# Attention of layer 0: TensorE's products with values ahead of the projections, its transposes of the probabilities behind them

## The chip, the cores and the metric

The kernel runs on one core of a Trainium2 chip. The metric is the device time of one execution, in microseconds (us); the time given for a kernel is the median of its runs.

## The reference

The whole kernel is a small transformer: image patches and text are joined to 16 batch elements of 165 tokens with 256 features, followed by layer 0 (attention, then a mixture of 8 experts) and layer 1 (another attention, another mixture of experts). The change lies in layer 0's attention alone. Cut to that, with the head size `HD` of 16 and `NH` of 16 heads:

```python
h = h + _L0_attn_ref(_layernorm(h, axis=-1), wq, wk_a, wk_b, wv_a, wv_b, wo)

def _L0_attn_ref(x, wq, wk_a, wk_b, wv_a, wv_b, wo):
    q = (x @ wq.T).reshape(b, s, NH, HD).transpose(0, 2, 1, 3)
    k = (x @ wk_a.T @ wk_b.T).reshape(b, s, NH, HD).transpose(0, 2, 1, 3)
    v = (x @ wv_a.T @ wv_b.T).reshape(b, s, NH, HD).transpose(0, 2, 1, 3)
    q = _apply_decoupled_rope(q, cosf, sinf, DROPE)
    k = _apply_decoupled_rope(k, cosf, sinf, DROPE)
    scores = jnp.einsum('bhqd,bhkd->bhqk', q, k) / np.float32(np.sqrt(HD))
    attn = jax.nn.softmax(scores, axis=-1)
    out = jnp.einsum('bhqk,bhkd->bhqd', attn, v)
    out = out.transpose(0, 2, 1, 3).reshape(b, s, NH * HD)
    return out @ wo.T
```

All data is float32. The rotation of queries and keys depends on the head alone, and is folded into the weights ahead of this stage. The product with `wo` belongs to the next stage.

## The kernel before

The program is a chain of stages, each a block with one instruction stream per engine; between two stages all engines meet. The stage of the change is `attend0` (L694). It works through the batch elements one after the other: one *step* is one batch element `t` (16 in all). `turns` (L725) writes step 0 and step 15 out and puts the 14 between into a loop of 7 passes with two steps each.

A step handles the 16 heads as 8 *units* `u` of two heads, and the units in 4 *slots* `d` of two units (2d and 2d+1). Of the 165 tokens, 128 are the main part and 37 the remainder, so a unit has three score blocks: main queries of either head, and the remainder queries of both.

TensorE's groups in a slot, with their lines:

- `scores(t, n, d)` (L772, products L780 and L783): queries by keys for both units, into PSUM banks `ST` + u % 4. It waits for `pT_sb`, VectorE's copies of the transposed probabilities of two slots earlier, since those lie in the same banks.
- `turn_probs(t, d)` (L786, transposes L791 and L795): the probabilities of a slot are turned, the main rows back into the unit's own score bank, the remainder rows of both units into the one bank `TR`. It waits for `exps_done` of each unit and, ahead of L795, for `pTr_sb`.
- one of `project_latents`, `project_q`, `project_k_and_v` (L744, L752, L761) for batch element t + 1, in slots 0, 1 and 2. Slot 3 has none.
- `weigh_values(t, n, d)` (L799, products L808, L811, L815): the transposed probabilities by the values and by ones (which gives the sums of the softmax), all slots into the one PSUM bank `O`. It waits for `o_sb` (the copies out of that bank, of the slot before), for `pT_sb` and for `pTr_sb`.

The other engines have an order written out by hand too, and the change leaves it alone:

- VectorE (`step`, L892): for each unit the negated maxima of the scores (L896, after `s_ready`), and behind them `keep_probs` of the unit two earlier (L884, copies L886 and L888, after `pT_ready`). After slot 2 it keeps the next keys (L863), after slot 3 the next values (L871 to L873), after slots 0 and 2 it scales finished outputs (L879, L881).
- ScalarE (`step`, L979): in a slot first `keep_out` (L969, four copies L975 and L976, after `o_ready`), for the values' group that TensorE made in the slot before; then the three exponentials of the even unit (L993, after `max_ready`), `keep_rem_probs` (L964, copy L966, after `pTr_ready`), the three exponentials of the odd unit, and in slots 0 and 1 `keep_latents` (L956, L957) and `keep_q` (L962).
- POOL splits queries and keys by head (L930, L938) once in a step.

The probabilities of slot d are thus turned in slot d + 1 and multiplied with the values in slot d + 2. The ends of these waits are counted by semaphores, which are raised by the last instruction of a group.

Of the kernel before, what the change touches and what calls it, by code (L numbers as in the profile page):

```python
# [693 lines left out]
def attend0(nc, sem, m):  # L694

    with ExitStack() as ctx:
# [25 lines left out]
        NS = NU // 2  # L722
# [10 lines left out]
        with nc.Block() as block:  # L733
# [9 lines left out]
            def _(pe):  # L743
                def project_latents(t, first=False):  # L744
                    if not first:
                        pe.wait_ge(k_sb, t)
                    for c in range(DK):
                        last = pe.matmul(ps[:, KB, 0:SEQ], m.wlat[:, c, :], m.xT[:, c, bass.ds(t * SEQ, SEQ)],
                                         start=(c == 0), stop=(c == DK - 1))
                    last.then_inc(lat_ps, 1)  # L750

                def project_q(t, first=False):  # L752
                    if not first:
                        pe.wait_ge(v_sb, t)
                    for n in range(DK):
                        for c in range(DK):
                            last = pe.matmul(ps[:, QB, n * SEQ:(n + 1) * SEQ], m.wq[:, c, n * 128:(n + 1) * 128],
                                             m.xT[:, c, bass.ds(t * SEQ, SEQ)], start=(c == 0), stop=(c == DK - 1))
                    last.then_inc(q_ps, 1)

                def project_k_and_v(t):  # L761
                    pe.wait_ge(lat_sb, t + 1)
                    pe.wait_ge(q_sb, t + 1)
                    keys = lambda n: pe.matmul(ps[:, KB, n * SEQ:(n + 1) * SEQ], m.wkb[0:LAT, n * 128:(n + 1) * 128],
                                               lat[0:LAT, :], start=True, stop=True)
                    keys(0)
                    pe.matmul(ps[:, QB, 0:D], lat[LAT:128, 0:MAIN], m.wvb[LAT:128, :], start=True, stop=True)
                    keys(1).then_inc(k_ps, 1)
                    pe.matmul(ps[0:3 * REM, QB, D:2 * D], lat3[LAT:128].rearrange("p t r -> p (t r)"),
                              m.wvb[LAT:128, :], start=True, stop=True).then_inc(v_ps, 1)  # L770

                def scores(t, n, d):  # L772
                    if d == 0:
                        pe.wait_ge(kd_ready, t + 1)
                        pe.wait_ge(qd_ready, t + 1)
                    pe.wait_ge(pT_sb, t * NU + 2 * d + 2)
                    both = [(u, u // 4, slice(32 * (u % 4), 32 * (u % 4) + 32)) for u in (2 * d, 2 * d + 1)]
                    for ab in range(2):
                        for u, c, rows in both:
                            pe.matmul(ps[:, ST + u % 4, ab * SEQ:(ab + 1) * SEQ], q[rows, n, c, 0:MAIN],  # L780
                                      kd[rows, n, c, ab, :], start=True, stop=True)
                    for u, c, rows in both:
                        pe.matmul(ps[:, ST + u % 4, 2 * SEQ:3 * SEQ], qd[rows, n, c].rearrange("p a t -> p (a t)"),  # L783
                                  k[rows, n, c, :], start=True, stop=True).then_inc(s_ready, 1)

                def turn_probs(t, d):  # L786

                    for u in (2 * d, 2 * d + 1):
                        pe.wait_ge(exps_done, t * NU + u + 1)
                        for s in range(3):  # L790
                            last = pe.transpose(ps[:, ST + u % 4, s * 128:(s + 1) * 128], p[:, u % 4, 0:MAIN, s], m.ident[:])  # L791
                        last.then_inc(pT_ready, 1)
                    pe.wait_ge(pTr_sb, t * NS + d + 1)
                    for u in (2 * d, 2 * d + 1):
                        last = pe.transpose(ps[0:3 * REM, TR, u % 2 * 128:(u % 2 + 1) * 128],  # L795
                                            p[:, u % 4, MAIN:SEQ, :].rearrange("p t s -> p (t s)"), m.ident[:])
                    last.then_inc(pTr_ready, 1)

                def weigh_values(t, n, d):  # L799
                    if d == 0:  # L800
                        pe.wait_ge(v_sb, t + 1)
                    pe.wait_ge(o_sb, t * NS + d + 1)
                    pe.wait_ge(pT_sb, t * NU + 2 * d + 6)
                    pe.wait_ge(pTr_sb, t * NS + d + 2)
                    both = [(u, slice(64 * (u % 2), 64 * (u % 2) + VW)) for u in (2 * d, 2 * d + 1)]
                    for ab in range(2):
                        for u, rows in both:
                            pe.matmul(ps[rows, O, 0:SEQ], v[:, n, u, ab, :], pT[:, u % 4, ab, :],  # L808
                                      start=(ab == 0), stop=False, skip_group_check=True)
                    for u, rows in both:  # L810
                        pe.matmul(ps[rows, O, 0:MAIN], vr[:, n, u, 0, :], pTr[:, u % 4, :],  # L811
                                  start=False, stop=True, skip_group_check=True)
                    for ab in range(2):
                        for u, rows in both:
                            last = pe.matmul(ps[rows, O, MAIN:SEQ], vr[:, n, u, 1 + ab, :],  # L815
                                             pTr[:, u % 4, ab * REM_B:ab * REM_B + REM],
                                             start=False, stop=(ab == 1), skip_group_check=True)
                    last.then_inc(o_ready, 1)

                def step(t, n, first, last):  # L820
                    for d in range(NS):
                        scores(t, n, d)
                        if d >= 1:
                            turn_probs(t, d - 1)
                        elif not first:
                            turn_probs(t - 1, NS - 1)
                        if not last:
                            if d == 0:
                                project_latents(t + 1)
                            if d == 1:  # L830
                                project_q(t + 1)
                            if d == 2:
                                project_k_and_v(t + 1)
                        if d >= 2:
                            weigh_values(t, n, d - 2)
                        elif not first:
                            weigh_values(t - 1, 1 - n, d + 2)

                project_latents(0, True)
                project_q(0, True)  # L840
                project_k_and_v(0)
                turns(pe, step)
                turn_probs(B - 1, NS - 1)
                weigh_values(B - 1, 1, NS - 2)
# [1742 lines left out]
```

## Time and profile before

| | |
|---|---|
| median of 3 runs | 1023.09 us (1022.65 to 1023.53) |
| profiled execution, its own time | 1020.06 us |
| its span, first to last instruction | 1018.3 us |
| mean granted clock of TensorE, share of full speed | 0.889 |
| busy over the span: TensorE products | 852.7 us, 84% |
| busy: TensorE weight loads (PEld) | 726.1 us, 71% |
| busy: VectorE (DVE) | 683.9 us, 67% |
| busy: ScalarE (ACT) | 572.4 us, 56% |
| busy: GpSimd (POOL) | 242.6 us, 24% |
| layer 0's attention | 51.0 to 323.3 us of the span |

The shares over the span mix stages with different limits, so they say little of one stage. The attention of layer 0 has to be read from its own stretch. In the timeline, neighbouring instructions of one line are merged into one row: it shows when the first started, how long it was until the last ended, and how many there were (for TensorE one product in the code is two instructions where it is float32 of few rows). The end of a row can lie behind the start of the engine's next one, since instructions overlap in its pipeline; the distance between two starts is then what a group costs its engine.

### The profile page before, as it was taken

To read this page: it belongs to the slowest core of one execution; us is meant where nothing else is said; L and a number is where in the kernel's file an instruction comes from. 1 tells how busy PE (TensorE), PEld (TensorE's weight loads), DVE (VectorE), ACT (ScalarE), POOL (GpSimd) and SP (SyncE) were. 2 spreads that over 40 slices of the span, in tenths; PEclk is the share of its full clock that TensorE was granted. 3 is DMA by queue.
4 is the path that set the end of the run, shared out by engine and by line. 5 is a ranking of instruction groups with operands and counts; after the bars stand their busy time and mean duration, and the time that the engine had idled before them with its cause. 6 is when DMAs were issued, how large, how long until landed. Compare 5 with 4: busy or idle time off the path is not lost. (4 is left out here: it accounts for less than half of the span.)

```text
span 1018.3 us, 18973 instructions
## 1 busy us (share of the span) xinstructions
PE 852.7 (84%) x6148; PEld 726.1 (71%) x6149; DVE 683.9 (67%) x1622; ACT 572.4 (56%) x1490; POOL 242.6 (24%) x243
## 2 busy tenths in 40 slices
PE   7589999999997943999999975958741299999995
PEld 5478888888886832888888863734741279988885
DVE  6668888888786653767676733479647566666762
ACT  4749898898985623455555533451520355556661
POOL 1211111101110011333333320046020225545422
PEclk9879999999999956999999996978555589999998
DMA  9294000000000644556565617300620135555511
GB/s 329 71 267 172 0 0 0 0 0 0 0 1 12 172 88 150 189 169 192 158 203 160 201 21 189 149 1 1 179 88 0 28 120 131 128 129 127 127 21 21
DMA packets 72548, 101.71 MB, mean 100 GB/s; under 512 B 13320, under 2 KB 59945, under 8 KB 72201
## 3 DMA queue, kind: packets, MB, share of 16 engines
q1 hardware_dynamic: 60761, 85.10, 26.3%
q0 software_dynamic: 11520, 15.88, 8.6%
q8 instruction: 22, 0.36, 0.1%
q10 hardware_dynamic: 224, 0.20, 0.1%
q14 instruction: 21, 0.17, 0.1%
HBM read 81.52 MB, written 21.87 MB: 102 GB/s over the span
## 5 line engine op out<-in xcount | busy, mean ns | idle before, releaser
L993 ACT ACTIVATE probs<-psum,neg_max 128x165 f32<-128x165 f32 x384 | 139.6, 484 | 24.8 <-DVE neg_max L896 24.0
L1605 ACT ACTIVATE e_hT<-psum,b1T 128x128 f32<-128x128 f32 x224 | 61.0, 383 | 98.2 <-PE psum L1557 98.2
L896 DVE TENSOR_REDUCE neg_max<-psum 128x3 f32<-128x495 f32 x128 | 85.4, 668 | 42.4 <-PE psum L783 40.5
L1567 PE MATMUL psum<-w,e_hT 128*128 x448 | 101.4, 379 | 1.1 <-ACT e_hT L1605 1.1
L2398 PE MATMUL psum<-e_xT,e_w_parts 128*128 128x512 f32 x384 | 93.3, 402 | 2.1 <-DVE e_xT L2465 2.1
L2411 PE MATMUL psum<-e_w_parts,e_hT_high 128*128 128x256 f32 x512 | 94.0, 284 | 0.0
L1549 PE MATMUL psum<-w_split,e_xT 128*128 128x512 f32 x336 | 85.6, 404 | 7.4 <-DVE e_xT L1637 5.0
L1567 PEld LDWEIGHTS psum<-w,e_hT 128*128 128x128 f32 x448 | 83.0, 190 | 11.5 <-issue 1.3
L2436 ACT ACTIVATE e_h<-psum,e_b1T 128x512 f32<-128x512 f32 x64 | 44.1, 689 | 82.2 <-PE psum L2398 75.7
L2398 PEld LDWEIGHTS psum<-e_xT,e_w_parts 128*128 128x128 f32 x384 | 73.3, 193 | 19.7 <-issue 2.5
L2411 PEld LDWEIGHTS psum<-e_w_parts,e_hT_high 128*128 128x128 f32 x512 | 80.3, 192 | 0.0
L2358 POOL DMA_INDIRECT out<-xT,row x32 | 54.9, 1717 | 105.7 <-DVE xT L2487 103.5
L1681 POOL DMA_INDIRECT h<-e_y,row_to x28 | 44.4, 1587 | 148.4 <-DVE e_y L1653 148.4
L1643 DVE COPY e_u<-psum 128x512 f32<-128x512 f32 x56 | 38.7, 691 | 56.5 <-PE psum L1549 56.5
L1549 PEld LDWEIGHTS psum<-w_split,e_xT 128*128 128x128 f32 x336 | 62.1, 192 | 20.2 <-DVE e_xT L1637 5.4
L1253 DVE TENSOR_TENSOR w_split<-w_raw,w_split 128x1024 fp32r<-128x1024 f32 x56 | 65.8, 1217 | 12.7 <-ACT w_split L1246 12.7
L2411 PE MATMUL psum<-e_w_parts,e_hT_low 128*128 128x256 f32 x256 | 72.4, 283 | 0.0
L2473 DVE TENSOR_TENSOR e_hT_low<-e_h,e_hT_high 128x512 fp32r<-128x512 f32 x64 | 44.3, 692 | 39.1 <-ACT e_hT_high L2437 37.4
L791 PE MATMUL psum<-ident,probs 128*128 128x128 f32 x384 | 62.3, 298 | 0.5 <-ACT probs L993 0.5
L791 PEld LDWEIGHTS psum<-ident,probs 128*128 128x128 f32 x384 | 49.7, 201 | 12.2 <-issue 11.3
L780 PE MATMUL psum<-k_by_parity,q 32*128 32x165 f32 x512 | 54.5, 330 | 4.5 <-POOL k_by_parity L938 3.7
L1246 ACT CAST w_split<-w_raw 128x1024 fp32r<-128x1024 f32 x56 | 56.9, 1093 | 0.0
(309 smaller groups left out, 1906.2 us busy)
## 6 DMA issues: line engine op xcount, KB each, us to landing
w_raw<-in_w SPq DMA_DIRECT2D x28, 1024.0 KB, 4.9
expert_w<-in_w SPq DMA_DIRECT2D x16, 1024.0 KB, 7.4
w<-in_w SPq DMA_DIRECT2D x8, 1024.0 KB, 11.3
h<-h SPq DMA_DIRECT2D x4, 720.0 KB, 7.8
h<-h SPq DMA_DIRECT2D x4, 600.0 KB, 6.2
text<-in_txt SPq DMA_DIRECT2D x4, 512.0 KB, 10.7
out<-h SPq DMA_DIRECT2D x2, 1024.0 KB
patches<-in_patches SPq DMA_DIRECT2D x4, 384.0 KB, 4.7
```

The costliest lines, as they stand in the source:

```text
L780: pe.matmul(ps[:, ST + u % 4, ab * SEQ:(ab + 1) * SEQ], q[rows, n, c, 0:MAIN], kd[rows, n, c, ab, :], start=True, stop=True)
L791: last = pe.transpose(ps[:, ST + u % 4, s * 128:(s + 1) * 128], p[:, u % 4, 0:MAIN, s], m.ident[:])
L896: dve.tensor_reduce(nmax[:, u % 4, :], ps[:, ST + u % 4, 0:3 * SEQ] .rearrange("p (s t) -> p s t", s=3), AX.X, ALU.max, negate=True)\
L993: x = act.activation(p[:, u % 4, :, s], ps[:, ST + u % 4, s * SEQ:(s + 1) * SEQ], ACT.Exp, bias=nmax[:, u % 4, s:s + 1])
L1246: act.copy(m.w1_split[:, n, 0, at], m.w1_raw[:, n, at]).then_inc(m.w1_high, 1)
L1253: dve.tensor_tensor(m.w1_split[:, n, 1, at], m.w1_raw[:, n, at], m.w1_split[:, n, 0, at].bitcast(F32), ALU.subtract).then_inc(m.w1_low, 1)
L1549: last = pe.matmul(ps[:, UB + f, :], xT[:, n, a, c, :], w1[:, n, b, c, f * 512:(f + 1) * 512], start=(c == a == b == 0), stop=(c == DK - 1 ...
L1567: last = pe.matmul(ps[:, YB + n, 0:D], hT[:, c, :], w2f[:, bass.ds(e * (FK * D) + c * D, D)], start=(c == 0), stop=(c == FK - 1))
L1605: last = act.activation(hT[:, f * 4 + c, :], ps[:, TB + f, c * 128:(c + 1) * 128], ACT.Gelu, bias=b1T[:, bass.ds(e * FK + f * 4 + c, 1)])
L2358: pool.indirect_dma_start(out, bass.IndirectOffsetOnAxis(m.row1[:, c:c + 1], 0), y[:, e % 2, s, :], None, compute_op=ALU.add).then_inc(add ...
L2398: last = pe.matmul(ps[:, HB + f % 4, :], w1[:, n, a, c, f * 128:(f + 1) * 128], xT[:, b, c, :], start=(k == c == 0), stop=(k == 2 and c == ...
L2411: last = pe.matmul(ps[:, YB + s % 2, 0:D], hT[a][:, f, s * 128:(s + 1) * 128], w2[:, n, b, f, :], start=(f == k == 0), stop=(f == FK - 1 a ...
```

## The change

In each step's slot TensorE runs the value products right behind the scores, then the projection, and the transposes of the probabilities last. Before, it ran transposes, projection, value products. Which slot each group works for stays the same.

```diff
                 def step(t, n, first, last):
                     for d in range(NS):
                         scores(t, n, d)
-                        if d >= 1:
-                            turn_probs(t, d - 1)
+                        if d >= 2:
+                            weigh_values(t, n, d - 2)
                         elif not first:
-                            turn_probs(t - 1, NS - 1)
+                            weigh_values(t - 1, 1 - n, d + 2)
                         if not last:
                             if d == 0:
                                 project_latents(t + 1)
...
                                 project_k_and_v(t + 1)
-                        if d >= 2:
-                            weigh_values(t, n, d - 2)
+                        if d >= 1:
+                            turn_probs(t, d - 1)
                         elif not first:
-                            weigh_values(t - 1, 1 - n, d + 2)
+                            turn_probs(t - 1, NS - 1)
```

The instruction streams of VectorE, ScalarE, POOL and the DMA queues are the same in both kernels; TensorE's holds the same instructions in another order.

TensorE in the last slot of the first step (no projection), before the change; in brackets the semaphores that a row waits for:

```order
L783 MATMUL psum<-k,q_rem_by_parity 128x165 x2
L791 MATMUL psum<-ident,probs 128x128 [waits a0_exps_done]
L791 MATMUL psum<-ident,probs 128x128 x2
L791 MATMUL psum<-ident,probs 128x128 [waits a0_exps_done]
L791 MATMUL psum<-ident,probs 128x128 x2
L795 MATMUL psum<-ident,probs 111x128 [waits a0_pTr_sb]
L795 MATMUL psum<-ident,probs 111x128
L808 MATMUL psum<-probs_T,v 64x165 [waits a0_pTr_sb,a0_pT_sb,a0_o_sb]
L808 MATMUL psum<-probs_T,v 64x165 x3
L811 MATMUL psum<-probs_rem_T,v_rem 64x128 x2
L815 MATMUL psum<-probs_rem_T,v_rem 64x37 x4
```

The same slot with the change:

```order
L783 MATMUL psum<-k,q_rem_by_parity 128x165 x2
L808 MATMUL psum<-probs_T,v 64x165 [waits a0_pTr_sb,a0_pT_sb,a0_o_sb]
L808 MATMUL psum<-probs_T,v 64x165 x3
L811 MATMUL psum<-probs_rem_T,v_rem 64x128 x2
L815 MATMUL psum<-probs_rem_T,v_rem 64x37 x4
L791 MATMUL psum<-ident,probs 128x128 [waits a0_exps_done]
L791 MATMUL psum<-ident,probs 128x128 x2
L791 MATMUL psum<-ident,probs 128x128 [waits a0_exps_done]
L791 MATMUL psum<-ident,probs 128x128 x2
L795 MATMUL psum<-ident,probs 111x128 [waits a0_pTr_sb]
L795 MATMUL psum<-ident,probs 111x128
```

The value products and their wait for `o_sb` now stand ahead of the transposes, and the transposes stand directly ahead of the next slot's scores.

TensorE in the slot before that one (keys' and values' projection), with the change; before it ran the transposes (L791, L795) behind L783 and the value products behind L769:

```order
L783 MATMUL psum<-k,q_rem_by_parity 128x165 x2
L808 MATMUL psum<-probs_T,v 64x165 [waits a0_pT_sb,a0_pTr_sb,a0_o_sb,a0_v_sb]
L808 MATMUL psum<-probs_T,v 64x165 x3
L811 MATMUL psum<-probs_rem_T,v_rem 64x128 x2
L815 MATMUL psum<-probs_rem_T,v_rem 64x37 x4
L764 MATMUL psum<-latents,wkb 128x165 [waits a0_q_sb,a0_lat_sb]
L767 MATMUL psum<-wvb,latents 128x256
L764 MATMUL psum<-latents,wkb 128x165
L769 MATMUL psum<-wvb,latents_rem 111x256
L791 MATMUL psum<-ident,probs 128x128 [waits a0_exps_done]
L791 MATMUL psum<-ident,probs 128x128 x2
```

The projection keeps its place in the middle; what stands on either side of it is exchanged.

## Rows read from the trace of the kernel before

**Rows 1.** One stretch: length, busy of PE, PEld, DVE, ACT, POOL, granted clock, DMA, GB/s

```profile
156.00:172.00 16.00, 15.97 (x184) 14.03 (x182) 13.33 (x35) 14.36 (x49) 2.02 (x4) 1.00 0.00 0
```

**Rows 2.** Timeline, slot without projection and the next: start us, us, engine, instruction [idle before]

```profile
153.19 0.83 PE L780 MATMUL psum<-k_by_parity,q 32*128 32x165 f32 x8
...
154.23 0.96 PE L791 MATMUL psum<-ident,probs 128*128 128x128 f32 x6
...
154.33 0.68 DVE L896 TENSOR_REDUCE neg_max<-psum 128x3 f32<-128x495 f32 x1
...
154.92 0.42 DVE L886 COPY probs_T<-psum 128x256 f32<-128x256 f32 x1
...
155.04 1.09 ACT L993 ACTIVATE probs<-psum,neg_max 128x165 f32<-128x165 f32 x3 [0.46 <-DVE neg_max L896]
...
155.39 0.66 DVE L896 TENSOR_REDUCE neg_max<-psum 128x3 f32<-128x495 f32 x1
...
156.22 1.10 ACT L993 ACTIVATE probs<-psum,neg_max 128x165 f32<-128x165 f32 x3
156.30 0.22 DVE L888 COPY probs_T<-psum 128x74 f32<-128x74 f32 x1
...
156.58 0.83 PE L780 MATMUL psum<-k_by_parity,q 32*128 32x165 f32 x8
...
157.34 0.29 ACT L975 COPY out_values<-psum 32x165 f32<-32x165 f32 x1
...
157.62 0.96 PE L791 MATMUL psum<-ident,probs 128*128 128x128 f32 x6
...
158.24 0.29 ACT L976 COPY out_sums<-psum 32x165 f32<-32x165 f32 x1
```

**Rows 3.** Timeline, the slots with projections

```profile
158.54 0.58 PEld L748 LDWEIGHTS psum<-xT,wlat 128*128 128x128 f32 x4
...
159.30 0.79 PE L808 MATMUL psum<-probs_T,v 128*64 128x165 f32 x8
...
159.72 1.10 ACT L993 ACTIVATE probs<-psum,neg_max 128x165 f32<-128x165 f32 x3
...
160.44 0.83 PE L780 MATMUL psum<-k_by_parity,q 32*128 32x165 f32 x8
...
161.25 0.29 ACT L975 COPY out_values<-psum 32x165 f32<-32x165 f32 x1
...
162.40 1.14 PEld L757 LDWEIGHTS psum<-xT,wq 128*128 128x128 f32 x8
...
163.64 1.10 ACT L993 ACTIVATE probs<-psum,neg_max 128x165 f32<-128x165 f32 x3
...
163.72 0.78 PE L808 MATMUL psum<-probs_T,v 128*64 128x165 f32 x8
...
165.04 0.28 ACT L975 COPY out_values<-psum 32x165 f32<-32x165 f32 x1
...
167.02 0.40 PE L764 MATMUL psum<-latents,wkb 64*128 64x165 f32 x1
...
168.08 0.78 PE L808 MATMUL psum<-probs_T,v 128*64 128x165 f32 x8
```

**Rows 4.** Stretches of 8 us with TensorE partly busy

```profile
32.00:40.00 8.00, 4.85 (x26) 2.82 (x24) 5.13 (x22) 4.79 (x13) 0.00 (x0) 1.00 0.09 24
704.00:712.00 8.00, 6.05 (x26) 2.73 (x24) 7.80 (x9) 0.51 (x1) 4.40 (x4) 0.79 0.01 2
```

**Rows 5.** Timeline, the first scores of the stage

```profile
60.08 1.47 PE L780 MATMUL psum<-k_by_parity,q 32*128 32x165 f32 x8 [3.73 <-POOL k_by_parity L938]
...
62.03 1.47 PE L748 MATMUL psum<-xT,wlat 128*128 128x165 f32 x4
```

**Rows 6.** Waits from 60 to 316 us: who for whom, us in total, times, longest

```profile
PEld psum L791 <- issue: 11.3, 62, 0.3
PEld psum L808 <- issue: 10.2, 43, 0.3
```

## The prediction

> **What bounds the kernel now.** I read the table of stretches first. In the stretch 156 to 172 us [rows 1], which is one step of layer 0's attention (one batch element), TensorE is busy 15.97 of 16.00 us at a granted clock of 1.00, VectorE 13.33 and ScalarE 14.36. One step is 16.03 us: a slot starts with its score products at 153.19 [rows 2], and the value products that close the fourth slot from there start at 168.08 [rows 3] and take 1.14 us (below), to 169.22. So TensorE sets the pace here and everything it does counts, but ScalarE is only 1.6 us per step behind it. That is the first thing to see: a little waiting put into either engine's queue closes that gap.
>
> The second is the order in which one slot hands its data round, from the timeline. I write S for the scores of slot d, T for the transposes of the probabilities of slot d-1, P for a projection of the next batch element, W for the products with values of slot d-2. Before, TensorE runs S, T, P, W. In the slot that starts at 156.58 [rows 2]: S at 156.58, T at 157.62. T's second pair needs the exponentials of 156.22, which end at 157.32, so it comes 0.3 us after them and does not wait. ScalarE then starts its four copies of the sums (keep_out, L975/L976) at 157.34 and ends the last at 158.24 + 0.29 = 158.53. W starts at 159.30 [rows 3], after those copies. W and P thus cover two latencies: ScalarE's keep_out, and VectorE's copies of the transposes (L886/L888), which the next S waits for. The cover is thin already: in the slot without a projection the last copy ends at 156.30 + 0.22 = 156.52 and S starts at 156.58, 2.35 us after its T at 154.23 [rows 2].
>
> **The change part by part.** No instruction is added or removed, and no DMA moves. In 15 of 16 steps W comes right behind S and T goes to the end. There are three edits.
>
> 1. *W moves up, ahead of P and T.* W waits for `o_sb`, the end of keep_out for the slot before, because all value products share PSUM bank O. Keep_out stands on ScalarE behind the second exponentials of the same pair of units that T needs. So T, which used to wait for the exponentials alone, now also waits for keep_out and for W. S takes 1.04 us to the next group (153.19 to 154.23), after which W would want bank O at 157.62 in the slot shown, and gets it at 158.53 at the earliest.
>
> 2. *T moves down, directly ahead of the next S.* That S waits for VectorE's copies of T. The 1.1 to 2.5 us of W and P that hid them now stand ahead of T. Cover gone: all of it.
>
> 3. *VectorE's and ScalarE's orders do not change*, so what is queued behind the waits shifts too. VectorE takes the maxima of unit 2d, then the copy of unit 2d-2, which waits for T, then the maxima of 2d+1. The second maxima therefore come behind T, and the second exponentials, keep_out, W and the next T behind them. This closes a ring through three engines that does not depend on S at all. ScalarE's copy of the remainder probabilities (L966) also waits for T, but it ends before the second maxima do.
>
> The ring, hop by hop, with the distances of the trace:
> - maxima to their exponentials, 154.33 to 155.04: 0.71 [rows 2]
> - exponentials to keep_out: 156.22 to 157.34, 1.12 [rows 2], where keep_out follows directly; with keep_latents between them 159.72 to 161.25, 1.53; with keep_q 163.64 to 165.04, 1.40 [rows 3]
> - keep_out to W: the four copies, 157.34 to 158.53, 1.19, and the 0.06 that S took to start after the copy it waited for (156.52 to 156.58): 1.25 [rows 2]
> - W to the next group: 159.30 to 160.44, 1.14 [rows 3]
> - P if there is one: latents 158.54 to 159.30, 0.76; queries 162.40 to 163.72, 1.32; keys and values 167.02 to 168.08, 1.06 [rows 3]
> - T to VectorE's copy: 154.23 to 154.92, 0.69 [rows 2]
> - copy to the second maxima: 154.92 to 155.39, 0.47 [rows 2]
>
> A slot without a projection: 0.71 + 1.12 + 1.25 + 1.14 + 0.69 + 0.47 = 5.38, against 3.39 now (153.19 to 156.58). The latents' slot adds 0.76: 6.14. The queries' slot: 0.71 + 1.53 + 1.25 + 1.14 + 1.32 + 0.69 + 0.47 = 7.11. Keys' and values': the same with 1.40 and 1.06, 6.72. A step: 25.35 us, 9.32 more than 16.03. Fourteen steps are whole: 130.5 us.
>
> The ends. The first step has no W in two slots. Its second slot exposes the copies behind T (2.35 instead of 1.1 to the next group, and a colder clock, say +0.9). Its third is S 1.04, W 1.14, P 1.06, T to S 2.35 = 5.6 against 4.4 (+1.2), its fourth a full ring (+2.0). The last step has three distances of 5.38 for 3.39 (+6.0), and behind it one W stands ahead of the last T instead of beside the copies (+1.2). Together +11.3.
>
> Sum: 130.5 + 11.3 = **+141.8 us**. The profiled execution took 1020.06, which gives 1161.9. It lies 3.0 under the median of the timed runs (1023.09), so for a median I say **1165 us**. All later stages are untouched: they start some 140 us later and cost what they did.
>
> What I cost at nothing: the projections' readers. Keys are copied in the third slot and split on POOL before the next step's S; the new slots are longer than the old, so they have more room, not less. VectorE's reciprocal stands behind the last copy of an even slot and delays only the first maxima of the next, which have some 2 us to spare in a 5 us slot.
>
> **TensorE's clock** is the open price. In the new order it would be busy for about 16.0 of 25.35 us, 63%, with gaps up to 1.3 us. The trace shows stretches like that both ways: 32 to 40 us is busy 4.85 of 8 at 1.00, while 704 to 712 is busy 6.05 of 8 at 0.79, so the clock fell in it [rows 4]. At the lower level (1.2 GHz) S takes 60.08 to 62.03, 1.95 us for 1.04 [rows 5], a factor of 1.88. The Trainium skill (TensorE: Matmul & The Clock Gate, "A second HAM failure mode: psum-queue depth-cycling") says that frequent short idling between groups can make the clock swing between its levels. By that rule the sum would move towards the clock rival below; by the 32 to 40 row it stays. I take the higher clock: the gaps are short and spread evenly.
>
> **The rivals.**
> - *The clock falls for the stage.* With the factor of 1.88 on all its work, W becomes 2.14 (+1.0 a slot), T to its copy 0.69 becomes at most 1.30 (+0.6), the projections' 3.14 become 5.9 (+2.8): up to 9.2 a step more, and 25.35 becomes 34.6. If the 0.6 is 0.3, since part of that hop is not TensorE's, it is 8.0 a step instead of 9.2. The price is 14 times 8.0 to 9.2, 112 to 129 us, if the clock stays down all through: 1277 to 1294. More likely it swings, with about half: 1225. Against it: 32 to 40 [rows 4].
> - *keep_out hides, only the copies show.* If ScalarE came to keep_out early enough, the slot would be S 1.04 + W 1.14 + T to S 2.35 = 4.53, a step 4 x 4.53 + 3.14 = 21.3, +5.2 x 14 + 7 = +80, 1103 us. For it: ScalarE has 1.6 us free per step. Against: keep_out stands behind exponentials which stand behind T's own copy.
> - *Not slower: TensorE stays full.* The mechanism is the small gaps ahead of T and W that the table of waits puts down to issue, 11.3 and 10.2 us [rows 6]: with W, which needs nothing fresh, right behind S, weight loads for both could run ahead, and if VectorE's and ScalarE's slack took the rest, up to 21.5 us go: 1001.6. It decides if keep_out ends within 1.04 us of S's start and the copies within that of T's; at 158.53 against 157.62 it does not. The Trainium skill (Perfetto Trace Analysis, "Identifying the Most-Contended Engine") would judge TensorE by its weight loads rather than its products. They fill 14.03 of 16.00 [rows 1], so by that measure 1.97 us a step, 27.6 us over 14 steps, could still be won. The row agrees that they leave this; the gaps that I can name come to less.
> - *No change:* the gaps open and W's early finish pays them back exactly, within 0.2% (2 us), which is what a measurement of this kernel can tell from nothing.
>
> **How the numbers follow.** Forecast 0.68; clock falls or swings 0.19; copies only 0.08; not slower 0.02 faster, 0.03 the same. The forecast's own bounds: the hop from exponentials to keep_out is 1.12 here, while 1.53 and 1.40 with a copy between leave only some 0.9 for the exponentials: 0.2 less in two slots a step is -6 us; 0.1 us a slot by which hops overlap or stretch, -6 or +6; and the ends, -4 or +6. So 1149 to 1177. The range of 8 in 10 takes that in with some room and the clock rival up to its swings: 1135 to 1275. Slower by over 0.2%: 0.95.
>
> **What would show it.** TensorE busy about 10 of 16 us between 80 and 430, step 25.3 us; L808 waiting for L976 and L780 waiting for L888, each 0.5 us or more in most of the 63 slots; VectorE's idle before L886 becoming its largest. Slots of 5.4, 6.1, 7.1 and 6.7. L780 waits of 1.3 us but no wait of L808 for L976 would be the second rival, a PEclk below 9 the first. A step under 20 us would mean that I closed a ring that the code leaves open.

## The result and the profile after

The changed kernel takes 1247.26 us (median of 4 runs, 1242.44 to 1252.31) against 1023.31 before: 1.220 times as long, with a 95% interval of 1.2175 to 1.222. That lies in the stated range, but 82 us above the value I had given. The profiled execution took 1246.3 us at a span of 1244.4.

The added time is all in layer 0's attention, from its first scores to the first product with `wo`: 263.5 us before (60.08 to 323.61), 488.3 after (60.96 to 549.23). Rows of the page that answer to the table of before:

```profile
PE 969.1 (78%) x6148; PEld 823.0 (66%) x6149; DVE 688.2 (55%) x1622; ACT 582.1 (47%) x1490; POOL 242.3 (19%) x243
...
PE   7587777777788787789199999976778425999996
...
PEclk9778777777766666868599999997976556999998
```

The same line of the page of before:

```profile
PEclk9879999999999956999999996978555589999998
```

TensorE is *more* busy than before, 969.1 us for 852.7, with the same 6148 instructions. The digits of PEclk say why: between the third and the seventeenth slice they are 6 to 8, where before all of this stage but its start was 9. The whole stage in the kernel before, as one stretch (columns as in [rows 1]):

```profile
60.08:323.61 263.53, 257.47 (x2861) 225.71 (x2861) 212.32 (x538) 229.61 (x750) 30.21 (x60) 0.98 0.12 36
```

The stage after the change, and three stretches of it:

```profile
60.96:549.23 488.27, 372.53 (x2861) 321.42 (x2861) 216.30 (x538) 239.66 (x750) 30.10 (x60) 0.73 0.06 20
...
144.00:160.00 16.00, 12.69 (x92) 11.33 (x88) 5.40 (x14) 6.62 (x23) 0.27 (x2) 0.68 0.00 0
160.00:176.00 16.00, 11.12 (x108) 9.54 (x108) 8.17 (x21) 9.11 (x28) 1.73 (x4) 0.86 0.00 0
384.00:400.00 16.00, 13.99 (x92) 12.01 (x90) 7.77 (x20) 8.34 (x27) 0.00 (x0) 0.50 0.00 0
```

The granted clock is 0.73 over the stage, and changes within it: 0.68 and 0.86 in two stretches that follow each other, 0.50 later. It was 0.98 before. The waits from 60 to 540 us (who for whom, us in total, times, longest):

```profile
DVE probs_T L886 <- PE psum L791: 230.0, 63, 5.7
ACT probs_rem_T L966 <- PE psum L795: 203.3, 63, 5.5
...
PEld psum L780 <- DVE probs_T L888: 71.4, 61, 1.4
PEld psum L808 <- issue: 66.7, 58, 1.7
PE psum L780 <- DVE probs_T L888: 57.7, 62, 1.2
...
PE psum L808 <- ACT out_sums L976: 34.9, 40, 1.5
...
PE psum L808 <- issue: 17.8, 18, 1.3
PEld psum L791 <- issue: 7.4, 14, 0.7
```

All three engines now wait for one another. TensorE's scores wait for the copies of the transposes in 62 of 63 slots, its value products for keep_out in 40 (in 18 more they wait as long, but the table names no releaser), and VectorE and ScalarE wait for the transposes in every one. Before, TensorE had small gaps at most [rows 6]. The timeline of one slot without a projection, in a place where the clock is high, shows the ring hop by hop:

```profile
319.49 0.66 DVE L896 TENSOR_REDUCE neg_max<-psum 128x3 f32<-128x495 f32 x1
...
320.18 1.08 ACT L993 ACTIVATE probs<-psum,neg_max 128x165 f32<-128x165 f32 x3 [0.24 <-DVE neg_max L896]
...
320.68 0.83 PE L780 MATMUL psum<-k_by_parity,q 32*128 32x165 f32 x8 [1.15 <-DVE probs_T L888]
...
321.08 0.29 ACT L975 COPY out_values<-psum 32x165 f32<-32x165 f32 x1
...
322.40 0.78 PE L808 MATMUL psum<-probs_T,v 128*64 128x165 f32 x8 [0.61 <-ACT out_sums L976]
...
323.54 0.95 PE L791 MATMUL psum<-ident,probs 128*128 128x128 f32 x6
...
324.19 0.43 DVE L886 COPY probs_T<-psum 128x256 f32<-128x256 f32 x1 [0.88 <-PE psum L791]
...
324.68 0.67 DVE L896 TENSOR_REDUCE neg_max<-psum 128x3 f32<-128x495 f32 x1
...
325.87 0.83 PE L780 MATMUL psum<-k_by_parity,q 32*128 32x165 f32 x8 [1.15 <-DVE probs_T L888]
```

From second maxima to second maxima: 0.69 to the exponentials, 0.90 to keep_out, 1.32 to W, 1.14 to T, 0.65 to the copy, 0.49 to the next maxima, together 5.19. The slot, from scores to scores, is 325.87 - 320.68 = 5.19 too, so the ring sets it and the scores only ride along. Reckoned was 5.38 [rows 2, 3].

The same passage where the clock is low (the slot of the queries' projection):

```profile
302.67 0.83 PE L780 MATMUL psum<-k_by_parity,q 32*128 32x165 f32 x8 [1.01 <-DVE probs_T L888]
...
305.10 1.37 PE L808 MATMUL psum<-probs_T,v 128*64 128x165 f32 x8 [1.32 <-ACT out_sums L976]
...
307.20 2.57 PE L757 MATMUL psum<-xT,wq 128*128 x8
...
309.57 1.49 PE L791 MATMUL psum<-ident,probs 128*128 128x128 f32 x6
...
310.45 0.43 DVE L886 COPY probs_T<-psum 128x256 f32<-128x256 f32 x1 [5.67 <-PE psum L791]
...
312.12 0.83 PE L780 MATMUL psum<-k_by_parity,q 32*128 32x165 f32 x8 [0.64 <-DVE probs_T L888]
```

W takes 2.10 us to the next group instead of 1.14, the queries 2.37 instead of the 1.32 of [rows 3], T to its copy 0.88 instead of 0.65, and all three stand in the ring. This slot is 9.45 us long; where the clock stays high, in waits_filled below, the same slot takes 7.0. The products are slower, and since they are links of the ring, no other engine's slack takes it up.

### The profile page after: what moved, and what is told of

Its sections match the earlier page's. It is cut to its first block and busy times, and to the rows that moved or that the text cites. A ratio compares the mean times of both kernels' runs of the same rounds, so it can differ in the third digit from the quotient of the medians.

```text
span 1244.4 us, 18945 instructions
## 1 busy us (share of the span) xinstructions
PE 969.1 (78%) x6148; PEld 823.0 (66%) x6149; DVE 688.2 (55%) x1622; ACT 582.1 (47%) x1490; POOL 242.3 (19%) x243
## 5 line engine op out<-in xcount | busy, mean ns | idle before, releaser
L886 DVE COPY probs_T<-psum 128x256 f32<-128x256 f32 x128 | 53.8, 420 | 231.2 <-PE psum L791 231.1
L966 ACT COPY probs_rem_T<-psum 111x256 f32<-111x256 f32 x64 | 23.8, 372 | 203.5 <-PE psum L795 203.5
L808 PE MATMUL psum<-probs_T,v 128*64 128x165 f32 x512 | 71.0, 415 | 54.1 <-ACT out_sums L976 36.2
L780 PE MATMUL psum<-k_by_parity,q 32*128 32x165 f32 x512 | 61.6, 364 | 61.4 <-DVE probs_T L888 57.7
L780 PEld LDWEIGHTS psum<-k_by_parity,q 32*128 32x128 f32 x512 | 43.4, 212 | 77.3 <-DVE probs_T L888 71.4
L808 PEld LDWEIGHTS psum<-probs_T,v 128*64 128x64 f32 x512 | 40.5, 175 | 73.3 <-issue 66.7
L791 PE MATMUL psum<-ident,probs 128*128 128x128 f32 x384 | 79.9, 364 | 0.8 <-ACT probs L993 0.8
L791 PEld LDWEIGHTS psum<-ident,probs 128*128 128x128 f32 x384 | 67.7, 215 | 11.2 <-issue 7.4
## 6 DMA issues: line engine op xcount, KB each, us to landing
w<-in_w SPq DMA_DIRECT2D x8, 1024.0 KB, 11.3
```

The lines of the kernel that those rows point to most:

```text
L886: dve.tensor_copy(pT[:, u % 4, :, 0:MAIN], ps[:, ST + u % 4, 0:2 * MAIN].rearrange("p (a t) -> p a t", a=2))
```

## The experiments

*Step* below is the distance from one batch element's queries' projection to the next one's, the mean over 14 distances of the profiled execution (the first, in which step 0's own products have hardly begun, is left out); *clock* is the granted clock over the stage. All times are medians; the kernel before took 1023.4, 1021.9 and 1022.4 us beside the three sets of experiments.

| kernel | us | times before (95%) | step, us | shortest step | clock |
|---|---|---|---|---|---|
| before | 1023.3 | 1 | 15.97 | 15.3 | 0.98 |
| the change | 1247.3 | 1.2175 to 1.222 | 30.84 | 28.29 | 0.73 |
| scores_twice | 1209.9 | 1.177 to 1.190 | 28.14 | 25.18 | 0.87 |
| waits_filled | 1187.5 | 1.160 to 1.164 | 26.64 | 25.18 | 0.92 |
| waits_filled_128 | 1186.4 | 1.158 to 1.164 | 26.49 | 26.27 | 0.98 |
| maxima_first | 1203.8 | 1.169 to 1.182 | 28.06 | 23.64 | 0.79 |
| reads_first | 1116.1 | 1.089 to 1.100 | 22.03 | 21.01 | 0.94 |
| keep_out_early | 1098.8 | 1.072 to 1.078 | 20.86 | 20.74 | 0.98 |
| keep_early_maxima_first | 1066.8 | 1.043 to 1.047 | 18.95 | 18.86 | 0.98 |
| order_swt_p | 1145.7 | 1.118 to 1.124 | 23.68 | 21.43 | 0.86 |
| order_spt_w | 1039.6 | 1.012 to 1.018 | 17.09 | 17.03 | 0.98 |
| order_stw_p | 1039.6 | 1.015 to 1.021 | 17.18 | 17.00 | 0.98 |

### More work, less time: scores_twice

The first question was how much of the loss is the ring, and how much the clock. The scores' products are run twice, only the second round raises the semaphore.

```diff
-                    for ab in range(2):
+                    for again in range(2):
...
+                            last = pe.matmul(ps[:, ST + u % 4, 2 * SEQ:3 * SEQ], ...
+                            if again:
+                                last.then_inc(s_ready, 1)
```

> The changed kernel with every slot's score products made twice (the second overwrites the first; only the second raises the semaphore). It adds some 1.04 us of TensorE work per slot, in the place where TensorE waits for keep_out. Theory A (ring of 25.1 us a step at the high clock, and the rest of the loss, 5.5 us a step, from the low clock that the gaps bring): the clock stays near 1.00 in the stage, a slot without projection is 5.6 us (2.1 to W, then 3.5), a step 25.9, the time 1160 to 1180 us, faster than the changed kernel although it does more. Rival B (the low clock has another cause, or the ring itself is 30.6 us long): slots as in the changed kernel or longer by up to 1 us, 1250 to 1310 us.

1209.9 us, so the kernel with 768 more instructions on TensorE (384 products; in this stage's traces every product is two instructions, those of 128 rows too, and only a transpose is one) is 37 us *faster* than the change without them. Rival B is out. But the clock came to 0.87 only, and the time lies 30 us above the top of what theory A gave. The steps show both: the shortest is 25.18 us (A: 25.9), the longest 31.78. The first of the short ones (99.94 to 125.12 us) lies where the clock is 1.00.

### Both waits filled: waits_filled

Besides, four products with a result nobody reads run behind T, in a bank that is free there:

```diff
+                def fill(t, n, d):
+                    pe.wait_ge(*((v_sb, t + 1), (lat_sb, t + 2), None, (k_sb, t + 2))[d])
...
+                            pe.matmul(ps[:, bank, ab * SEQ:(ab + 1) * SEQ], q[rows, n, 0, 0:MAIN],
+                                      kd[rows, n, 0, ab, :], start=True, stop=True)
...
+                        if not last and d != 2:
+                            fill(t, n, d)
```

> The kernel with scores made twice, and besides four products whose result nobody reads behind the transposes of slots 0, 1 and 3, into a PSUM bank that is free there: they fill TensorE's other wait, the one for the copies of T. The first filling took the changed kernel from 1247 to 1210 us at a granted clock of 0.87 in the stage. Theory A (the gaps bring the clock down, and the ring at the high clock is 25.2 us a step): the clock is 0.97 or more, slots are 6.0, 7.0, 6.8 and 5.4 throughout, 1155 to 1180 us. Rival B (the clock comes down for another reason, and a second filling only adds work): 1215 to 1260 us.

1187.5 us, faster again with again more work: another 22 us. It is a little slower than A's 1155 to 1180, with a clock of 0.92 and not 0.97. Two pairs of starts of the queries' projection, and the stretches of 16 us around the second pair:

```profile
180.68 1.39 PE L757 MATMUL psum<-xT,wq 128*128 x8
...
205.86 1.39 PE L757 MATMUL psum<-xT,wq 128*128 x8
...
258.84 1.39 PE L757 MATMUL psum<-xT,wq 128*128 x8
...
284.05 1.39 PE L757 MATMUL psum<-xT,wq 128*128 x8
```

```profile
256.00:272.00 16.00, 14.04 (x166) 12.52 (x162) 7.79 (x18) 9.09 (x29) 2.00 (x4) 1.00 0.00 0
272.00:288.00 16.00, 15.45 (x162) 14.18 (x160) 8.86 (x24) 10.03 (x32) 0.00 (x0) 1.00 0.00 0
```

25.18 and 25.21 us. With the scores alone doubled the shortest was 25.18 as well. Slot by slot it is 6.03, 7.01, 6.78 and 5.36, where the prediction had 6.14, 7.11, 6.72 and 5.38. I take it for the length of the ring at the high clock. It can be a little too long: the slot without a projection is 5.36 in the two filled kernels and 5.20 in the change itself, which would be 0.2 us a step, and the change has no whole step at the high clock to compare.

The clock still fell at times. In this piece (TensorE, and two stretches of half a microsecond) it fell between 229.5 and 230 us:

```profile
226.25 1.39 PE L829 MATMUL psum<-k_by_parity,q 32*128 32x165 f32 x8
227.47 0.83 PE L781 MATMUL psum<-k_by_parity,q 32*128 32x165 f32 x8
228.14 0.44 PE L784 MATMUL psum<-k,q_rem_by_parity 32*128 32x165 f32 x4
228.41 0.73 PE L781 MATMUL psum<-k_by_parity,q 32*128 32x165 f32 x8
228.98 0.44 PE L784 MATMUL psum<-k,q_rem_by_parity 32*128 32x165 f32 x4
229.90 1.37 PE L811 MATMUL psum<-probs_T,v 128*64 128x165 f32 x8 [0.48 <-ACT out_sums L990]
```

```profile
229.00:229.50 0.50, 0.42 (x7) 0.17 (x4) 0.05 (x1) 0.48 (x3) 0.00 (x0) 1.00 0.00 0
229.50:230.00 0.50, 0.10 (x2) 0.11 (x4) 0.50 (x1) 0.17 (x1) 0.00 (x0) 0.54 0.00 0
```

Ahead of it TensorE had run without a break, for the last 3.2 us with products of 32 rows only, and then waited 0.48. The clock was still 1.00 when that wait began, and fell in it. The value products behind are at the low clock (1.37 for 0.78).

### Filled with products of 128 rows: waits_filled_128

> The changed kernel, scores made once, with four products of 128 rows (the latents' weights by the next element's columns, their result read by nobody) behind the scores of every slot and behind the transposes of slots 0, 1 and 3. The same waits are filled as in waits_filled, with products of 128 instead of 32 rows; there the clock still fell, for instance at 229.5 us, behind 3.2 us of nothing but 32-row products. Theory A1 (what counts for the clock is not only that TensorE is busy but with how large products): the clock is 0.98 or more in the stage, every step 25 to 25.6 us, 1150 to 1172 us. Theory A2 (busy time alone counts, and 32-row products do as well): clock 0.92 and 1180 to 1200 us, as there. Rival B (filling adds work and nothing else): above 1200 us.

Scores are made once here; in either wait run four products of `wlat` by columns of `xT`:

```diff
+                def fill(t, bank):
+                    for c in (0, 1):
+                        pe.matmul(ps[:, bank, 0:SEQ], m.wlat[:, c, :], m.xT[:, c, bass.ds((t + 1) * SEQ, SEQ)], start=True, stop=True)
...
+                        if not last:
+                            fill_ahead(t, d)
```

The clock came out as A1 said: over the stage, start included,

```profile
62.35:490.29 427.94, 394.78 (x3701) 346.77 (x3701) 215.63 (x538) 242.97 (x750) 30.14 (x60) 0.98 0.07 22
```

which is the 0.98 of the kernel before; 13 of 14 steps lie between 26.27 and 26.40, one, in which the clock fell, is 28.0. The time did not come out: 1186.4 us for 1150 to 1172. The filling behind the scores is longer than the wait that it fills (a slot without a projection is 5.83 us, not the 5.36 of waits_filled), and a step is 1.2 us longer. So the low clock comes with what TensorE itself does in this stage, and more work in its waits takes it away. Whether the rows of the products or something else that goes with them made 0.92 into 0.98 is not settled by one pair of kernels that differ in length and place of the filling too.

### The ring's links, one at a time

**keep_out_early** moves ScalarE's keep_out into the slot of its own value products:

```diff
-                        if d == 3:
-                            keep_out(t, 0)
-                        elif not first:
-                            keep_out(t - 1, d + 1)
                         for u in (2 * d, 2 * d + 1):
                             if u % 2 == 1:
+                                if d >= 2:
+                                    keep_out(t, d - 2)
+                                elif not first:
+                                    keep_out(t - 1, d + 2)
```

> The changed kernel with ScalarE's keep_out moved into the slot of its own value products, between the exponentials of the two units, so that W finds bank O free. Theory A (keep_out stands in the ring): a slot without projection falls from 5.2 to 4.6 us, a step to some 21.4 us at the high clock, 1100 us; if the clock still falls in part, up to 1170. Rival C (keep_out is only a shadow: the copies of T alone set the slot): no step shorter than 30 us, 1240 us or more.

1098.8 us, with a slot without a projection at 4.51 and the clock at 0.98. This is theory A's number nearly to the microsecond. In the timeline W now follows S at once (TensorE):

```profile
205.43 0.83 PE L780 MATMUL psum<-k_by_parity,q 32*128 32x165 f32 x8 [1.15 <-DVE probs_T L888]
...
206.47 0.78 PE L808 MATMUL psum<-probs_T,v 128*64 128x165 f32 x8
```

1.04 us, with no wait. Two thirds of the loss hung on this one link: 1.25 us of copying, and a clock that no longer falls. What holds the slot now is S, W and the wait for the copies of T: 1.04 + 1.14 + 2.33 = 4.51. That is the prediction's second rival, in which keep_out hides and only the copies show, made real by hand: it had 4.53 us and 1103.

**reads_first** puts both maxima ahead of both copies on VectorE, and both units' exponentials ahead of L966 on ScalarE. **maxima_first** does only the first of these:

```diff
                                 .then_inc(max_ready, 1)
+                        for u in (2 * d, 2 * d + 1):
                             if u >= 2:
                                 keep_probs(t, u - 2)
```

> The changed kernel with VectorE taking both maxima of a slot ahead of both copies of the transposes, and ScalarE both units' exponentials ahead of L966. Theory A (the second maxima behind T close the ring): slots without projection fall from 5.2 to 4.2 us, a step to 21.1 at the high clock, 1090 us; if the clock still falls in part, up to 1160. Rival C (only S waiting for the copies of T counts): moving the copies behind the maxima makes S later, 1250 us or more.

> The changed kernel with VectorE's order changed alone. Theory A (besides the ring through the second maxima there is one through ScalarE, where L966 waits for T and stands ahead of the second exponentials, a few tenths shorter): a slot without projection falls from 5.2 to 4.8 us only, a step to 23.6 at the high clock, so 1130 us, and with the clock falling in part 1160 to 1215. Rival (the ring runs through VectorE alone): as both reads first, 1116 us or less.

reads_first: 1116.1 us with the clock at 0.94 (A: 1090 at the high clock, up to 1160), slots without a projection 4.22. maxima_first: 1203.8, the same slots 4.84 where the clock was high. Both lengths are A's, 4.2 and 4.8. So there are two rings of nearly one length: through the second maxima (5.2) and, when that is cut, through L966 ahead of the second exponentials (4.8). The prediction dismissed the second with a clause; it was right that it did not bind, and it would have been wrong to take it for harmless.

**keep_early_maxima_first** cuts two links.

> The changed kernel with keep_out in its own slot (1099 us alone) and both maxima ahead of the copies. Theory A (two hops of the same ring): the gains add in part, a slot without projection is 4.0 to 4.2 us, a step some 19, 1065 to 1080 us. Rival C (once keep_out is out, the copies of T alone hold the slot): 1095 us or more.

1066.8 us, a step of 18.95. What is left is the copies of T, on which the scores wait in 57 slots (waits from 80 to 350 us):

```profile
PEld psum L780 <- DVE probs_T L888: 46.7, 56, 1.1
PE psum L780 <- DVE probs_T L888: 36.3, 57, 0.9
```

A slot without a projection is 4.21: S 1.04, W 1.14, and 2.03 from T to S. It is the chain of keep_out_early with a shorter last hop; in the change itself the ring through keep_out is longer and hides it. No order of the other engines tried here brings W, P, T down to the kernel before.

### The change's two moves apart

The same three groups in other orders, nothing else changed. **order_spt_w**: S, P, T, W.

> One part of the change alone: TensorE runs S, P, T, W. The transposes move behind the projection but stay ahead of the value products. Theory A (what costs is W ahead of T, which puts keep_out into T's way, and T next to S): W still covers keep_out and most of the copies' latency; a step is 16.5 to 17.6 us at the high clock, 1030 to 1042 us. Rival D (T's late place alone is what costs): the three slots with a projection lose as they do in the change, 1100 us or more.

**order_stw_p**: S, T, W, P.

> One part of the change alone: TensorE runs S, T, W, P. W moves ahead of the projection, T stays first. Theory A (W ahead of T is what closes the ring, W ahead of P alone is nearly free): W waits for keep_out some tenths in some slots, a step is 16.1 to 17.1 us, 1024 to 1040 us. Rival E (any W ahead of its old place waits for keep_out at once and costs it in every slot): W at 0.9 us earlier or more in three slots, up to 1 us each, 1065 us.

**order_swt_p**: S, W, T, P.

> One part of the change alone: TensorE runs S, W, T, P. W moves ahead, but the projections stay behind T. Theory A: the ring of 5.2 us holds in every slot, the projections leave it and keep_latents and keep_q (0.6 and 0.5 us) stay in: 5.2, 5.9, 5.7, 5.2, a step of 22 at the high clock, 1110 us; up to 1150 if the clock falls in part. Rival D (T next to S is what costs): the projections cover T's copies in three of four slots, so a step is 16 x 1 + some 2 = 18, 1055 us.

T behind P alone costs 16 us (1039.6), W ahead of P alone 17 (1039.6). Each time it is mainly the slot without a projection that grows, to 4.2 us from 3.4. W ahead of T, with P left behind to cover the copies, costs 124 us (1145.7), for A's 1110 to 1150: its slots without a projection are 5.20 us, the change's own length, and its clock falls to 0.86. So the larger part of the cost comes with W ahead of T. That puts rivals D and E out: P between T and the next S covers the copies in three of four slots, and the ring does not care. The rest of the change, P ahead of T as well, costs another 102 us (1247.3 for 1145.7), 7.2 us a step. Of these the prediction's hops give 3.14 for the three projections, which now stand in the ring. The clock also goes from 0.86 to 0.73; how the other 4 us divide was not measured.

## Why the prediction was right, and where it was not

The parts of the added time, from the steps: the profiled execution is 1246.3 - 1020.06 = 226 us longer, of which the stage has 225. Of those, 14 x (25.18 - 15.97) = 129 us are the ring at the high clock, 14 x (30.84 - 25.18) = 79 us the clock, and 17 the stage's ends. The 25.18 is from the filled kernels, so the line between the first two can be off by some 2 us; waits_filled got 60 of the 79 back.

- **TensorE is the bound, and a wait in its queue becomes time**: right. All the loss is in the stage [rows 1].
- **The ring through VectorE, ScalarE and TensorE**: right in its links and its size, 130.5 us for 129. Single hops were off both ways. Exponentials to keep_out is 0.90 in this slot where I took 1.12 [rows 2], and keep_out to W 1.32 for 1.25. Cutting each link gave the slot that it should.
- **The ends**: 11.3 for 17 us. Mis-sized; the three slots of the last step are 5.7 to 6.8 us long where I had 5.4, so the clock probably has a part here too.
- **The clock**: the step that failed. "I take the higher clock: the gaps are short and spread evenly." The stretch from 32 to 40 us [rows 4] that I leaned on stayed at 1.00 through gaps as long as these, the stage did not. Its PEclk fell below 9, the sign named for the first rival. It granted 0.73, and each step paid 5.7 us for it. The ring had been costed, and its effect on the clock left as a rival at 0.19, with a swing worth half, 1225 us, where it was nearer two thirds. The rule of the Trainium skill that stood beside it (TensorE: Matmul & The Clock Gate, "A second HAM failure mode: psum-queue depth-cycling") speaks of frequent short idling between groups and a clock that swings. By that rule the sum should have moved to the clock rival, and the trace agrees: 0.68, 0.86 and 0.50 in three stretches of one stage.
- **Copies only**: not in the change (5.19 us a slot, not 4.53), but it is what holds the slot once the ring is cut: 4.51 in keep_out_early, and 4.21 with the maxima first.
- **Not slower, and no change**: of the small issue gaps, those ahead of T did shrink, from 11.3 us in 62 places to 7.4 in 14, but W's wait for keep_out (34.9 us at the products) is far more than that. The rule of the Trainium skill on judging TensorE by its weight loads (Perfetto Trace Analysis, "Identifying the Most-Contended Engine") left 1.97 us a step to be won in the kernel before. No order tried here won any of it; the best, order_spt_w and order_stw_p, are 16 and 17 us slower.
- **The range**, 1135 to 1275, held because it reached across to the clock rival. The forecast's own bounds ended at 1177, 70 us below the time, so it was the width of the range and not the sum that took it in.

## What to carry to other kernels

When a group is moved in a queue that is full, follow not only what it will wait for but whether that work is itself queued behind something that waits for a group moved *behind* it; if so, there is a ring, and its length, added up over the engines, is the new period, whatever each engine has free. Cost the ring at both clocks: TensorE's products are links in it, and, as here, its waits can come with the low clock, which lengthens the links. A good test for that is to fill a wait with useless products: if the kernel gets faster, the clock was part of the loss.

## What the runs showed that was not expected

Useless work on TensorE made this kernel 37 and then 60 us faster (1247.3, 1209.9, 1187.5). And how busy TensorE is does not order the clocks: over the stage, keep_out_early kept 0.98 with TensorE busy 260.3 of 337.9 us (77%), scores_twice only 0.87 with 365.0 of 449.3 (81%), and waits_filled 0.92 with 394.4 of 431.6 (91%). Nor does the wait for T's copies, by these rows of keep_out_early and scores_twice over the stage:

```profile
PE psum L780 <- DVE probs_T L888: 71.2, 62, 1.2
```

```profile
PE psum L781 <- DVE probs_T L891: 65.9, 62, 1.2
```

The first kernel kept 0.98 with it and the second had 0.87, with 11.3 us of waits at W besides, none of them over 0.5 us. What does order the clocks is open.
